# Four graph layers on one core: the rectified source rows kept in DRAM, and vector operands in PSUM

### Which function is being tuned?

```python
h = jnp.maximum(_layernorm(x, axis=-1), 0.0)
x = x + _L0_gnn_ref(h, edge_index, ...)                 # 4 heads of 32, softmax over a destination's edges, elu
h = jnp.maximum(_layernorm(x, axis=-1), 0.0)
x = x + _L1_gnn_ref(h, edge_index, edge_attr_64, ...)   # the same with edge features in the logits
h = jnp.maximum(_layernorm(x, axis=-1), 0.0)
x = x + _L2_gnn_ref(h, edge_index, edge_type_8, ...)    # one of 8 weight matrices by edge type, a layer norm after it
h = jnp.maximum(_layernorm(x, axis=-1), 0.0)
x = x + _L3_gnn_ref(h, edge_index, ...)                 # 4 heads of 128, self loops, layer norm and relu after it
```

### What does the change do?

HT is gone. phase_a writes each chunk's rectified rows into one of two small tiles HTS and SP stores that to a DRAM tensor HTD (256 KB a chunk); the four later passes load it back, chunk by chunk, into one of two tiles HTL. Besides, some DVE operands move from SBUF to PSUM: in phase_c the product overwrites BK[b] and the scan reads it there; in phase_relations z lies in the bank that holds the turned sums, until the product with g2b; in phase_last the normed rows lie in the bank BK[5] until the last instruction, and beta is read from SBUF.

```diff
+    HTD = dram("HTD", (NCH * P, CH))
...
-    HT = sb("HT", [P, EP], F32)
-    ARENA = sb("ARENA", [P, 10240], F32)
+    ACOLS = 12288
+    ARENA = sb("ARENA", [P, ACOLS], F32)
...
# phase_a, SP: behind the chunk's other transfers (in l == 0 behind the three loads of X)
+                    if not first:
+                        store_us(j - 1, k)
...
+                def store_us(n, k):
+
+                    b, q = half(n, k)
+                    c = k * 4 + n
+                    sync_wait(sp, s_u, c + 1)
+                    sp.dma_start(HTD[bass.ds(c * P, P), :], HTS[b][:, :]).then_inc(st_ht[b], 16)
...
# phase_a, ACT
-                    act.activation(HT[:, bass.ds(c * CH, CH)], BK[2][:, :], ACT.Relu).then_inc(s_u, 1)
+                    at_least(act, st_ht[b], q * 16)
+                    if logits:
+                        at_least(act, lg_pe, c - 1)
+                    act.activation(HTS[b], BK[2][:, :], ACT.Relu).then_inc(s_u, 1)
...
# phase_c, SP, ahead of the loads of AB; the same in relations (waits hs) and last (waits gs)
+                    sync_wait(sp, hp, c - 1)
+                    sp.dma_start(HTL[b], HTD[bass.ds(c * P, P), :]).then_inc(ht_ld[b], 16)
...
# phase_c, TensorE
-                    at_least(te, ms, c - 1)
-                    te.matmul(BK[b][:, :], weights[:, :], HT[:, bass.ds(c * CH, CH)], start=True, stop=True).then_inc(hp, 1)
+                    at_least(te, ag, c - 1)
+                    te.wait_ge(ht_ld[b], q * 16 + 16)
+                    te.matmul(BK[b][:, :], weights[:, :], HTL[b], start=True, stop=True).then_inc(hp, 1)
...
# phase_c, DVE
-                    dve.tensor_tensor(MS[b], BK[b][:, :], AB[b], ALU.mult).then_inc(ms, 1)
+                    dve.tensor_tensor(BK[b][:, :], BK[b][:, :], AB[b], ALU.mult).then_inc(ms, 1)
...
-                    dve.tensor_tensor_scan(AG[b], CU[b], MS[b], 0.0 if first else AG[1 - b][:, CH - 1:CH],
+                    dve.tensor_tensor_scan(AG[b], CU[b], BK[b][:, :], 0.0 if first else AG[1 - b][:, CH - 1:CH],
...
# phase_relations: TensorE, ACT, DVE
+        Z = [BK[2 + i][:, :].rearrange("p (g f) -> p g f", g=G) for i in range(2)]
...
-                    at_least(te, z, c - 1)
+                    at_least(te, zt, c - 1)
...
-                        last = act.activation(HD[b][:, g, :], HD[b][:, g, :], ACT.Identity, bias=NZ[:, g:g + 1], scale=RZ[:, g:g + 1])
+                        last = act.activation(Z[b][:, g, :], Z[b][:, g, :], ACT.Identity, bias=NZ[:, g:g + 1], scale=RZ[:, g:g + 1])
...
-                    dve.tensor_tensor(HD[b], BK[2 + b][:, :].rearrange("p (g f) -> p g f", g=G), HD[b], ALU.add).then_inc(z, 1)
+                    dve.tensor_tensor(Z[b], Z[b], HD[b], ALU.add).then_inc(z, 1)
...
-                    dve.tensor_tensor(HD[b], HD[b], g2b[:, :].unsqueeze(1).broadcast_to([P, G, F]), ALU.mult).then_inc(zt, 1)
+                    dve.tensor_tensor(HD[b], Z[b], g2b[:, :].unsqueeze(1).broadcast_to([P, G, F]), ALU.mult).then_inc(zt, 1)
...
# phase_last, DVE
-                        last = dve.scalar_tensor_tensor(NEW[b][:, g, :], QL[b][:, g, :], RZ[:, g:g + 1],
+                        last = dve.scalar_tensor_tensor(NEWP[:, g, :], QL[b][:, g, :], RZ[:, g:g + 1],
...
-                    dve.tensor_tensor(NEW[b], NEW[b], BE.unsqueeze(1).broadcast_to([P, G, F]), ALU.add).then_inc(nb, 1)
+                    dve.tensor_tensor(NEWP, NEWP, be3b[:, :].unsqueeze(1).broadcast_to([P, G, F]), ALU.add).then_inc(nb, 1)
...
-                    dve.scalar_tensor_tensor(NEW[b], NEW[b], 0.0, OLD[b], ALU.max, ALU.add).then_inc(nw, 1)
+                    at_least(dve, sc[b], q * 64)
+                    dve.scalar_tensor_tensor(NEW[b], NEWP, 0.0, OLD[b], ALU.max, ALU.add).then_inc(nw, 1)
```

More of the change, by code:

```diff
@@ L740, in phase_a @@
         UDT = [take(CH) for _ in range(2)]
+        HTS = [take(CH) for _ in range(2)]
         LGS = [take(CH, 12) for _ in range(2)]
@@ L749, in pair @@
             return [sem(f"a{l}_{name}{i}") for i in range(2)]
-        s_ld, d_ldr, st_d0, st_lg, st_hd, e_ld = (pair(n) for n in
-            ("s_rows", "d_rows", "d0_stored", "logits_stored", "ud_stored", "edges_loaded"))
+        s_ld, d_ldr, st_d0, st_lg, st_hd, e_ld, st_ht = (pair(n) for n in
+            ("s_rows", "d_rows", "d0_stored", "logits_stored", "ud_stored", "edges_loaded", "us_stored"))
         (s_tr, d_tr, e_tr, s_xt, d_xt, e_xt, s_cen, d_cen, s_u, d_u_, lg_pe, lg_ev, s_st, d_st, fl) = (
@@ L869, in _ @@
                 chunks(sp, body, 2 if ph == 0 else 1)
+                store_us(0, NCH // U)
                 if l == 3:
@@ L875, in _ @@
                 n0, n1 = (NCH + 1) // 2, NCH // 2
-                for sems, used in ((st_d0, l == 0), (st_lg, logits), (st_hd, l == 3)):
+                for sems, used in ((st_ht, True), (st_d0, l == 0), (st_lg, logits), (st_hd, l == 3)):
                     if used:
@@ L1002, in project @@
                     at_least(te, lg_ev, c)
-                    te.matmul(BK[3][0:12, :], LS[:, l, :], HT[:, bass.ds(c * CH, CH)], start=True, stop=False)
+                    te.matmul(BK[3][0:12, :], LS[:, l, :], HTS[b], start=True, stop=False)
                     if l == 1:
@@ L1359, in take @@
             return v
+        HTL = [take(CH) for _ in range(2)]
+        ht_ld = [sem(f"c{l}_us_loaded{i}") for i in range(2)]
         AB = [take(CH) for _ in range(2)]
@@ L1365, in phase_c @@
         NEW = [take(G * (F + 1)).rearrange("p (g f) -> p g f", f=F + 1) for _ in range(2)]
-        MS = [take(CH) for _ in range(2)]
         AG = [take(CH) for _ in range(2)]
         if l == 0:
+            MS = [take(CH) for _ in range(2)]
             ZM, ZE, ZR = ([take(CH) for _ in range(2)] for _ in range(3))
-        assert a[0] <= 10240
+        assert a[0] <= ACOLS
         old_rows, new_rows = {0: (D0, T2), 1: (T2, T2)}[l]
@@ L1591, in take @@
             return v
+        HTL = [take(CH) for _ in range(2)]
+        ht_ld = [sem(f"r_us_loaded{i}") for i in range(2)]
         TYS = [take(CH // 2, 1).bitcast(BF16) for _ in range(2)]
         TY = BK[4]
+        Z = [BK[2 + i][:, :].rearrange("p (g f) -> p g f", g=G) for i in range(2)]
         RS = [take(CH) for _ in range(2)]
@@ L1824, in body @@
                     dve.wait_ge(row_ld[b], q * 32 + 32)
-                    dve.tensor_tensor(RS[b], HT[:, bass.ds(c * CH, CH)], RS[b], ALU.mult).then_inc(hs, 1)
+                    dve.wait_ge(ht_ld[b], q * 16 + 16)
+                    dve.tensor_tensor(RS[b], HTL[b], RS[b], ALU.mult).then_inc(hs, 1)
                     if not first:
@@ L1920, in phase_last @@
         flat = "p g f -> p (g f)"
+        HTL = [sb(f"HTL{i}", [P, CH], F32)[:, :] for i in range(2)]
+        ht_ld = [sem(f"l_us_loaded{i}") for i in range(2)]
         SB = [[take(CH) for _ in range(H)], [X3[h][:, :, :].rearrange(flat) for h in range(H)]]
```

25 lines of the change are left out of this document (13 added, 12 removed).

### What did one profiled run look like?

How to read it: one execution, slowest core, us unless ns; L and a number is a source line. 1 busy time by engine, 2 the same in 40 slices (tenths; PEclk the granted TensorE clock), 3 DMA queues, 4 the chain that set the end, 5 groups by cost and what they waited for, 6 DMA issues and landing times. The chain is left out here.

```text
span 4225.9 us, 48162 instructions
## 1 busy us (share of the span) xinstructions
PE 2903.4 (69%) x8712; PEld 1379.6 (33%) x8712; DVE 3257.6 (77%) x11839; ACT 2284.6 (54%) x6945; POOL 2582.3 (61%) x2318
## 2 busy tenths in 40 slices
PE   1656652443988864666677777888888599378886
PEld 1222211111433322333344443333333333134443
DVE  3444436664899988999999998999999633589997
ACT  0222220212777764888788886777777655133333
POOL 2777751766655532555577775777767577157776
PEclk7888875565999985777666777999999799699998
DMA  3999973875444443656644454555555255289986
GB/s 81 268 275 274 276 218 116 191 188 141 138 134 136 132 132 101 182 179 179 178 143 146 142 149 117 153 151 154 153 152 151 85 162 160 80 288 304 294 301 208
DMA packets 742417, 741.12 MB, mean 175 GB/s; under 512 B 98065, under 2 KB 530610, under 8 KB 742116
## 3 DMA queue, kind: packets, MB, share of 16 engines
q1 hardware_dynamic: 698212, 650.88, 51.2%
q0 software_dynamic: 43904, 87.17, 8.4%
HBM read 486.78 MB, written 254.11 MB: 175 GB/s over the span
## 5 line engine op out<-in xcount | busy, mean ns | idle before, releaser
L712 PE MATMUL Q<-WW,U3T 128*128 128x256 f32 x1568 | 510.8, 482 | 0.0
L778 POOL DMA_INDIRECT ARENA<-T,IDX x392 | 395.6, 1009 | 126.3 <-issue 104.2
L609 POOL TENSOR_TENSOR X<-X,be2b 128x512 f32<-128x512 f32 x196 | 232.5, 1186 | 289.8 <-ACT UU L679 203.1
L712 PEld LDWEIGHTS Q<-WW,U3T 128*128 128x128 f32 x1568 | 355.2, 238 | 163.3 <-issue 106.6
L892 DVE TENSOR_TENSOR X<-X,c0b 128x512 f32<-128x512 f32 x196 | 136.1, 695 | 308.6 <-DMA X<-in_x_dram 307.0
L646 ACT ACTIVATE U<-X,SMnm,SMr 128x128 f32<-128x128 f32 x784 | 321.0, 482 | 69.7 <-DVE SMnm L534 69.7
L1545 POOL DMA_INDIRECT T<-ARENA,ENDN x196 | 211.1, 1077 | 206.1 <-DVE ARENA L1486 150.5
L1717 PE MATMUL BK<-ARENA,W2T 128*128 128x512 f32 x392 | 232.1, 700 | 129.1 <-DVE ARENA L1835 129.1
L657 ACT ACTIVATE UU<-UU,SMnm,SMr 128x128 f32<-128x128 f32 x596 | 245.1, 484 | 128.5 <-DVE SMnm L524 128.5
L2139 POOL DMA_INDIRECT out_dram<-ARENA,ENDO x196 | 243.1, 1240 | 110.0 <-DVE ARENA L2104 62.3
L906 DVE BATCH_NORM_STATS2 STS<-ARENA 128x6 f32<-128x128 f32 x784 | 169.3, 278 | 167.7 <-DMA ARENA<-T,IDX 167.7
(11 more groups left out here) (269 smaller groups left out, 8212.3 us busy)
## 6 DMA issues: line engine op xcount, KB each, us to landing
ARENA<-AL SPq DMA_DIRECT2D x296, 256.0 KB, 6.4
T<-X SPq DMA_DIRECT2D x196, 258.0 KB, 3.8
ARENA<-T SPq DMA_DIRECT2D x196, 258.0 KB, 3.8
X<-T SPq DMA_DIRECT2D x196, 258.0 KB, 3.8
T<-X SPq DMA_DIRECT2D x196, 256.0 KB, 3.3
X<-in_x_dram SPq DMA_DIRECT2D x195, 256.0 KB, 6.0
out_dram<-O SPq DMA_DIRECT2D x195, 256.0 KB, 3.0
T<-ARENA SPq DMA_DIRECT2D x98, 258.0 KB
```

The source lines that it names most:

```text
L609: pool.tensor_tensor(x, x, be2b[:, :].unsqueeze(1).broadcast_to([P, G, F]), ALU.add).then_inc(d_xb, 1)
L712: last = te.matmul(Q[:, g, :], U3T[s5 % 2][:, g * P:(g + 1) * P], WW3[:, :], start=False, stop=g % 2 == 1)
L778: pool.indirect_dma_start(out=SR[b][:, g, :], out_offset=None, in_=source, in_offset=bass.IndirectOffsetOnAxis(ap=index[:, c * G + g:c * G ...
```

### What were the times without the change?

| | us |
|---|---|
| median of three executions | 4225.14 |
| the profiled execution, its own time | 4227.7 |
| its span (first to last instruction) | 4225.9 |

### What was predicted before the run?

DVE was taken to bound c1, relations and a1, transfers a0, both nearly last. Terms -65 - 36 + 31 + 10 + 5 + 1 + 1 + 3 + 4 (starts) = -46, off the 4225.14 median 4179, forecast 4180 us; own range 4150 to 4215, cases 4120 to 4250.

### What happened to the run time?

Faster: a run takes 1.5% less time than it did.

The changed kernel takes 4156.82 us (median of four executions, 4154.88 to 4164.78); the kernel before, run on the same chip, 4223.85 (4215.37 to 4230.2). The ratio is 0.985, 95% interval 0.982 to 0.987: 1.5% faster, and the interval does not reach 1.

A forecast was written before the change was run, and what follows sets the result against it.

The forecast's parts named there:

- c1, -65: Pass c1: period from 9.51 to 8.15 us over 49 chunks, 67 us gained, less 2 for the transfers.
- The two stalls: c1: DVE's scan and L590 no longer wait out POOL instructions, 1.01 and 0.48 us less per period.
- Relations, -36: Pass relations: L1814 saves 1.08 us per chunk, some 0.35 comes back at L1818; 0.73 x 49 = 36 us gained.
- the rival of the slow bank: Relations and c1: a bank is slower to read than SBUF, +15 us, total 4197; chance 0.05.
- a0, +31: Pass a0: the crossing makes 525 us of DMA work, at a share of 0.97 541 against 510: 31 us lost.
- c0, +10: Pass c0: DVE's 94 us of scatter waits stretch with the DMA share, +17; about half taken, 10 us lost.
- a1, a2, a3, +5: Passes a1, a2, a3: the share has room and the store comes behind other transfers; +1, +1, +3 us.
- Last, +5: Pass last: 368 + 33 us of transfers exceed the 400-us window and lead, DVE's gain is hidden; 5 us lost.
- The DMA ceiling: Rival in a0, c0, last: DMA shares stay where they are, net +41 us, total 4269; chance 0.15.
- The moved stall: Rival in c1 and relations: following two-operand DVE instructions stall instead, half the gain lost, total 4232; chance 0.17.
- The hidden crossing: Rival: a0 pays 15 us, c0, a1, a2, a3 nothing, the starts 2, last gains 25; total 4119; chance 0.13.
- The signs promised: Scan 1.28, c1 period near 8.15, L590 0.69, L1814 0.68, L1818 1.0; a0 571 at share 0.97, last about 525.

The follow-up runs named there:

- The operands alone: Against the kernel before, only the DVE operands move to PSUM, the rows staying on chip: 4065.25 us, ratio 0.965.
- the kernel with the rows twice: The changed kernel with the old rows loaded a second time in last, into tiles nobody reads: 4137.33 us, ratio 0.981 to the kernel before.
- crossing only: Against the kernel before, the rows cross DRAM while all DVE operands stay in SBUF: 4256.82 us, ratio 1.010.

### Why was the prediction right, and where not?

The total came out 23 us below the forecast and inside its own range, in part by luck: some terms were wrong in mechanism, a0 and c0 missed by 8 us each way and made up for each other, and most of what is left is last's miss of 24. Predicted against measured:

- **c1, -65 against -60.** The two stalls went as worked out, and L591 stayed free. This is what the Trainium skill, "SBUF — State Buffer", section "Who interferes with whom", says of the one that issues first; the trace agrees for L591, 0.68 where it starts 0.39 us ahead of L610; L610 takes 1.32 there, 0.14 more than in the earlier trace rows, while the two overlap by 0.29. The operands alone gave 72, the prediction's upper end of 73: the 0.13 us per period that it put on ACT's hand-over did not come, and DVE waits for ACT 1.5 us in all there. The term that was mis-sized is the crossing, "less 2 for the transfers": 12 to 17 us, since the sentence that the load "asks for a tile needed a chunk later" was wrong. TensorE does a chunk's product one chunk ahead of DVE and wanted it at once.
- **Relations, -36 against -38.** Each step came in its size: 678 for the product, 989 for the sum behind it, 683 for z, statistics 285 against 281. A bank is as quick to read as SBUF to within 6 ns here, and the rival of the slow bank falls. The estimated 65 ns that the Trainium skill, "VectorE: DVE Perf Modes", section "The TRN2 errata", would add are not there in the trace: 678 ns from a bank to SBUF and 683 with a bank as source and target, 684 in the earlier trace rows without one.
- **a0, +31 against +23.** The size was near, the reason was not: no DMA share set it, but SP's order: with the store in another place a0 took 535 at a share of 1.00. The prediction had said of a1 to a3 that the store is issued behind the chunk's other transfers; in a0 the load of X's fourth block comes after it, which the order before and after showed, and it was not followed.
- **c0, +10 against +18.** The scatters' landing does set c0, but that it stretches with the share is not shown: at a share of 0.80 the same code waited 91.6 us for scatters in the kernel with the rows twice, 93.8 before at 0.73; the 110.4 of the changed kernel came at 0.79. 18 was one execution; the means differ by 12. The prediction also gave the operands nothing in c0, and with them alone c0 took 308 in its one execution.
- **a1, a2, a3, +5 against +11.** a3 is 262 to 265 in every kernel with the crossing and 260 to 261 in the others, as forecast; in a1 and a2 the executions differ by more than the term.
- **Last, +5 against -19.** Here the step failed by which 368 + 33 us of transfers did not fit in 400 and "the transfers now lead". DMA share was read as a capacity. L2133 fell by 1.04 us a chunk, 1.05 forecast. The operands alone gave 37 of the 51 us, and the crossing took 18 of these, by its place or by how late it was issued and not by its bytes; 19 were left.
- **The rivals.** The DMA ceiling falls with a0 at 535 and last at 503 with more bytes. The moved stall falls with c1 at 401. The hidden crossing (4119) had more truth than its 0.13: placed well or loaded ahead, the crossing costs about nothing in a0, c1 and last.
- **The signs promised.** Scan 1.27, L591 0.68, L1838 0.68 and L1842 0.99 came. c1's period is 8.24 on average instead of 8.15, and a0 took 563 at a share of 0.94 instead of 571 at 0.97. "Last much shorter than 520" was a sign of being wrong, and it was.

### What carries over to other kernels?

Before giving bytes a price, ask at which place of which queue the transfer is issued and who stands behind it: the same crossing cost 23 us or nothing in a0, 12 to 17 or nothing in c1, 18 or nothing in last, by its place or by how far ahead it was issued. A DMA share near 1 is no proof that transfers lead; more bytes in the same stretch put it to the test. A DVE instruction with two SBUF operands next to POOL's elementwise work is worth a look at its duration beside the same form elsewhere, since one operand in a bank took 1.0 us off three of them (the scan, the product with g2b, the last sum of last) and 0.3 off a fourth.

### What did the runs show of the hardware?

- The time that the DMA engines' packets take per byte is not fixed: windows of last ran at 301 GB/s for a share of 0.92, 340 for 1.00, 369 for 1.03, and shares above 1 occur.
- POOL's issue of a scatter in c0 takes 1077 ns on average where the scan has two SBUF operands (before, crossing only) and 1010 where one lies in a bank (after, operands only): 211 and 198 us in all. What that gave c0 in time is not shown apart.
- ACT's scaling in place takes 430 ns in a bank and 482 in SBUF [L1770 and L1794, 196 each]; the prediction had no term for it. What it gave in time was not measured apart.
- Even a 128 x 4 instruction of DVE with two SBUF operands is held: L525 takes 645 ns on average in relations, the same form at L535 152, and L525 itself 142 in c1. In one period of relations it starts at 2889.17, inside POOL's L1912 (2888.64 to 2889.82), and ends at 2889.85.
- TensorE's granted clock, on average over c1, is 0.72 before and 0.74 with the crossing only; with the operands in PSUM it is 0.85 where the rows were there in time and 0.81 where TensorE waited for them 39 times. No run shows what that gave in time.
